# Two context tiles turned inside the last query head of a gated cross-attention block, with the query tensors laid out anew

### What is the reference?

```python
def attention(query, key, value, mask, wq, wk, wv, wo):     # key = value = ctx_4096 (8, 1500, 512)
    q = (query @ wq).reshape(bs, sq, 32, 128).transpose((0, 2, 1, 3))
    k = (key @ wk).reshape(bs, sk, 8, 1, 128)               # repeated for 4 query heads
    v = (value @ wv).reshape(bs, sk, 8, 1, 128)
    q = _apply_rope(q, 0)
    k = _apply_rope(k, 0)
    raw = jnp.einsum('bhqd,bhkd->bhqk', q, k) / scale
    attn = jax.nn.softmax(raw + mask, axis=-1)
    return jnp.einsum('bhqk,bhkd->bhqd', attn, v)...reshape(bs, sq, 4096) @ wo

x = x + tanh(g_xattn) * attention(layernorm(x), ctx_4096, ctx_4096, mask, wq, wk, wv, wo)
x = x + tanh(g_ffn) * top2_of_4_lora_experts(layernorm(x))
```

### What does the change do?

The query tensors of the high and low weights become one tensor for each of the two groups in flight, and the order of tensors in memory changes. `head_rows` is now the buffer of the even groups of queries, `q_rot` that of the odd ones, so that the last group lies in `q_rot`. The last pair of groups is unrolled on TensorE and VectorE. In the last head of the last group, TensorE turns context tile 0 ahead of the first quarter of the matmuls and tile 1 ahead of the third; ScalarE takes their high halves after the swap of the head before, and VectorE their low halves after its rotation. The last group is stored by the sync engine, behind the issue of the remaining six context loads, and GpSimd waits for that store ahead of its first low half of the keys. The order of C, V and K in the `first` tables is changed, and the value matmuls wait for the swap banks instead of the transposes for the query banks.

```diff
--- before.py
+++ after.py
@@ -71,8 +71,8 @@
     "turn": ("C0 C1 S0 S1 C2 C3 S2 S3 C4 C5 K00 S4 K01 S5 C6 C7 K02 K03 C8 C9 K10 K11 C10 C11 K12 K13 T0 T1 K20 K21 "
              "K22 PV0 K23 T2 V00 T3 V01 PV1 T4 PV2 V10 PV3 V11 T5 V20 V21 V30 V31 PV4 PV5"),
     "last": "S0 S1 S2 S3 S4 S5 O0 T0 T1 T2 PV0 T3 PV1 T4 PV2 T5 PV3 PV4 PV5 O1",
-    "first": ("C0 C1 C2 V00 C3 V01 C4 K00 C5 K01 K02 C6 K03 V10 C7 V11 C8 K10 C9 K11 C10 K12 C11 K13 V20 K20 K21 "
-              "K22 K23 V21 V30 V31"),
+    "first": ("C2 V00 C3 V01 C4 V10 C5 K00 C6 K01 V11 C7 K02 K03 C8 K10 C9 K11 C10 K12 C11 K13 V20 K20 K21 K22 "
+              "K23 V21 V30 V31"),
 }
 
 
@@ -83,7 +83,7 @@
              "V3 K2 out"),
     "pre": "exp0 swap0 exp1 swap1 Q K0 T0 T1 V4 T2 swap2 T3 wo0 T4 V5 T5 K1 K2 attn0 out",
     "last": "exp0 exp1 wo1 attn1 T0 T1 T2 T3 T4 T5 out wo2 attn2",
-    "first": "C0 C1 C2 C3 V0 C4 C5 C6 swap0 C7 V1 C8 C9 K0 C10 C11 swap1 Q K1 swap2 V2 K2 V3",
+    "first": "C2 C3 V0 C4 C5 C6 V1 C7 swap0 C8 C9 K0 C10 C11 swap1 Q K1 swap2 V2 K2 V3",
 }
 
 
@@ -95,7 +95,7 @@
     "turn": ("C0 C1 mask0 mask1 C2 C3 mask2 mask3 max0 C4 C5 mask4 mask5 max1 norm C6 C7 C8 C9 cos0 C10 C11 T0 sin0 rot0 "
              "inv cos1 T1 T2 T3 T4 Q V0 sin1 cos2 V1 rot1 sin2 T5 rot2 V2 V3 out"),
     "last": "mask0 mask1 mask2 max0 mask3 mask4 mask5 max1 norm inv O1 T0 T1 T2 T3 T4 T5 out",
-    "first": "C0 C1 C2 C3 V0 C4 C5 C6 cos0 sin0 C7 V1 rot0 C8 C9 C10 C11 cos1 sin1 rot1 Q cos2 sin2 V2 rot2 V3",
+    "first": "C2 C3 V0 C4 C5 C6 V1 C7 cos0 C8 sin0 C9 rot0 C10 C11 cos1 sin1 rot1 Q cos2 sin2 V2 rot2 V3",
 }
 
 
@@ -272,13 +272,13 @@
     std = sb("q_std", [ROWS, NTT])
     rstd = sb("q_rstd", [ROWS, NTT])
     xn = sb("q_xn", [ROWS, NTT, D])
+    wq_raw = sb("wq_raw", [P, 2, DC, GW])
+    wq_of = [[sb(f"wq{u}_{n}", [P, DC, GW], F32R) for n in ("hi", "lo")] for u in range(2)]
     xT = [sb(f"xT_{n}", [P, DC, TOK], F32R) for n in ("hi", "lo")]
-    wq_raw = sb("wq_raw", [P, 2, DC, GW])
-    wq_s = [sb(f"wq_{n}", [P, 2, DC, GW], F32R) for n in ("hi", "lo")]
     cos_t = sb("q_cos_t", [P, SQ])
     sin_t = sb("q_sin_t", [P, SQ])
     q_sine = sb("q_sine", [P, 2, B, SQ])
-    q_rot = [sb("q_rot", [P, B, REP, SQ]), shared.head_rows]
+    q_rot = [shared.head_rows, sb("q_rot", [P, B, REP, SQ])]
     xT_banks = shared.low_banks
     q_banks = ctx.enter_context(nc.psum_tensor("q_banks", [P, REP, BANK], F32))
 
@@ -358,7 +358,7 @@
         def wq_low(n, u):
 
             pool.wait_ge(wq_hi, n + 1)
-            nc.gpsimd.tensor_tensor(wq_s[1][:, u], wq_raw[:, u], f32(wq_s[0][:, u]), ALU.subtract).then_inc(wq_lo, 1)
+            nc.gpsimd.tensor_tensor(wq_of[u][1][:, :, :], wq_raw[:, u], f32(wq_of[u][0][:, :, :]), ALU.subtract).then_inc(wq_lo, 1)
 
         def two_groups(i, last):
             for u in range(2):
@@ -372,24 +372,24 @@
         for h in range(REP):
             head = slice(h * DH, (h + 1) * DH)
             pool.wait_ge(first_hi, h + 1)
-            nc.gpsimd.tensor_tensor(wq_s[1][:, 0, :, head], wq_raw[:, 0, :, head], f32(wq_s[0][:, 0, :, head]),
+            nc.gpsimd.tensor_tensor(wq_of[0][1][:, :, head], wq_raw[:, 0, :, head], f32(wq_of[0][0][:, :, head]),
                                     ALU.subtract).then_inc(first_lo, 1)
         with pool.Fori(0, pairs - 1) as i:
             two_groups(i, False)
         two_groups(pairs - 1, True)
 
-    def query_scalar(act):
+    def query_scalar(act, context_high):
         act.wait_ge(var_ready, 1)
         nc.scalar.activation(std[:, :], var[:, :], ACT.Sqrt).then_inc(std_ready, 1)
 
         def split_wq(n, u):
             act.wait_ge(wq_loaded[u], (n - u) * 8 + 16)
-            nc.scalar.activation(wq_s[0][:, u], wq_raw[:, u], ACT.Copy).then_inc(wq_hi, 1)
+            nc.scalar.activation(wq_of[u][0][:, :, :], wq_raw[:, u], ACT.Copy).then_inc(wq_hi, 1)
 
         for c in range(DC):
             head = slice(c * DH, (c + 1) * DH)
             act.wait_ge(wq_first[c], 16)
-            nc.scalar.activation(wq_s[0][:, 0, :, head], wq_raw[:, 0, :, head], ACT.Copy).then_inc(first_hi, 1)
+            nc.scalar.activation(wq_of[0][0][:, :, head], wq_raw[:, 0, :, head], ACT.Copy).then_inc(first_hi, 1)
             act.wait_ge(xT_banked, c + 1)
             nc.scalar.activation(xT[0][:, c, :], xT_banks[:, c, 0:TOK], ACT.Copy).then_inc(xT_hi, 1)
 
@@ -411,6 +411,9 @@
                                              q_banks[(1 - lo) * HALF:(2 - lo) * HALF, hh, 0:TOK], ACT.Copy).then_inc(q_swapped, 1)
                     if hh == 1 and not (first and u == 0):
                         store_group(i * 2 + (u - 1), 1 - u)
+                    if hh == REP - 2 and last and u == 1:
+                        for m in range(RING):
+                            context_high(m, m, m)
 
         def store_group(n, u):
 
@@ -422,9 +425,8 @@
         with act.Fori(1, pairs - 1) as i:
             two_groups(i, False, False)
         two_groups(pairs - 1, False, True)
-        store_group(HKV - 1, 1)
-
-    def query_tensor(pe):
+
+    def query_tensor(pe, context_transposes):
         pe.wait_ge(ident_ready, 1)
         for c in range(DC):
             for t in range(NTT):
@@ -434,7 +436,7 @@
                                          ident[0:ROWS, 0:ROWS])
             mm.then_inc(xT_banked, 1)
 
-        def two_groups(i):
+        def two_groups(i, last):
             for u in range(2):
 
                 pe.wait_ge(wq_lo, i * 2 + (u + 1))
@@ -444,19 +446,24 @@
 
                         pe.wait_ge(first_lo, hh + 1)
                     for c in range(DC):
+                        if last and u == 1 and hh == REP - 1 and c % 2 == 0:
+
+                            pe.wait_ge(q_free, HKV * REP + c // 2 + 1)
+                            context_transposes(0, c // 2, c // 2, c // 2)
                         if u == 0 and hh == 0:
 
                             pe.wait_ge(xT_lo, c + 1)
                         for n, (a, m) in enumerate(PASSES):
-                            mm = nc.tensor.matmul(q_banks[:, hh, 0:TOK], wq_s[a][:, u, c, hh * DH:(hh + 1) * DH],
+                            mm = nc.tensor.matmul(q_banks[:, hh, 0:TOK], wq_of[u][a][:, c, hh * DH:(hh + 1) * DH],
                                                   xT[m][:, c, :], start=(c == 0 and n == 0),
                                                   stop=(c == DC - 1 and n == len(PASSES) - 1))
                     mm.then_inc(q_ready, 1)
 
-        with pe.Fori(0, pairs) as i:
-            two_groups(i)
-
-    def query_vector(dve):
+        with pe.Fori(0, pairs - 1) as i:
+            two_groups(i, False)
+        two_groups(pairs - 1, True)
+
+    def query_vector(dve, context_low):
 
         dve.sem_inc(q_free, REP)
         dve.sem_inc(q_sined, REP)
@@ -501,11 +508,20 @@
                     nc.vector.tensor_tensor(q_rot[u][:, :, hh, :], bank, q_sine[:, s], ALU.add).then_inc(q_rotated, 1)
                     dve.wait_ge(q_rotated, i * heads2 + (n + 1))
                     dve.sem_inc(q_free, 1)
-
-        with dve.Fori(0, pairs) as i:
-            two_groups(i)
-
-    return query_sync, query_gpsimd, query_scalar, query_tensor, query_vector
+                    if hh == REP - 2 and last and u == 1:
+                        for m in range(RING):
+                            context_low(m, m, m)
+
+        with dve.Fori(0, pairs - 1) as i:
+            two_groups(i, False)
+        two_groups(pairs - 1, True)
+
+    def store_last(sp):
+
+        sp.wait_ge(q_rotated, HKV * REP)
+        sp.dma_start(q_dram[HKV - 1], q_rot[1][:, :, :, :].rearrange("p b h s -> p b (h s)")).then_inc(q_stored[1], 16)
+
+    return store_last, query_sync, query_gpsimd, query_scalar, query_tensor, query_vector
 
 
 def attention_part(nc, ctx, query, shared, cT, ctx_in, mask, wo, q_dram, inv_dram, attn_dram):
@@ -566,7 +582,7 @@
     def c_tile(m):
         return shared.c_slots[m % STAGE_RING]
 
-    query_sync, query_gpsimd, query_scalar, query_tensor, query_vector = query
+    store_last_queries, query_sync, query_gpsimd, query_scalar, query_tensor, query_vector = query
     block = ctx.enter_context(nc.Block())
 
     @block.sync
@@ -579,15 +595,16 @@
 
         for s in range(2):
             sp.sem_inc(attn_stored[s], 16)
-        load_q(0, 0)
-        sp.wait_ge(shared.q_stored[1], 16 * (HKV // 2 + 1))
         for m in range(STAGE_TILES, STAGE_RING):
             load_context(nc, sp, shared, ctx_v, 0, m)
-        load_q(0, 1)
+        load_q(0, 0)
         for m in range(STAGE_RING, NT):
 
             sp.wait_ge(t_ready, m - STAGE_RING + 1)
             load_context(nc, sp, shared, ctx_v, 0, m)
+        store_last_queries(sp)
+        sp.wait_ge(shared.q_stored[1], 16 * (HKV // 2 + 1))
+        load_q(0, 1)
 
         def store_attn(b, g):
 
@@ -656,6 +673,7 @@
             nc.gpsimd.tensor_tensor(k[1][:, c * SC:(c + 1) * SC], k_rot[:, s], f32(k[0][:, c * SC:(c + 1) * SC]),
                                     ALU.subtract).then_inc(k_lo, 1)
 
```

(24 more changed lines are left out.)

### What did one profiled run look like?

One profiled execution on the slowest core, in us unless ns is written; L12 is line 12 of the kernel. 1 busy time (PEld: TensorE's weight loads), 2 busy tenths in 40 slices (PEclk: granted clock), 3 DMA queues, 4 the chain that ended last, 5 costly groups with the idle time before them and its releaser, 6 DMA issues. The chain is left out here.

```text
span 2011.3 us, 32991 instructions
## 1 busy us (share of the span) xinstructions
PE 1980.4 (98%) x12404; PEld 1778.4 (88%) x12404; DVE 1234.9 (61%) x2639; ACT 1034.9 (51%) x1754; POOL 312.0 (16%) x227
## 2 busy tenths in 40 slices
PE   7999999999999999999999999999999999999998
PEld 7888999888999899988899988998899998999796
DVE  5755656666666666666666666666666666666544
ACT  5555546555555555555545555555544555455532
POOL 5511110111111111111111111110111111111200
PEclk9999999999999999999999999999999999999998
DMA  6711212111112212211211212221111112211270
GB/s 221 256 52 33 35 20 44 29 27 29 26 25 35 33 20 44 35 27 23 43 10 33 35 17 44 35 35 20 39 22 23 33 20 41 36 33 15 47 263 19
DMA packets 74903, 94.39 MB, mean 47 GB/s; under 512 B 22692, under 2 KB 49444, under 8 KB 74760
## 3 DMA queue, kind: packets, MB, share of 16 engines
q1 hardware_dynamic: 73608, 85.10, 20.5%
q10 hardware_dynamic: 1152, 7.34, 0.9%
HBM read 76.64 MB, written 15.77 MB: 46 GB/s over the span
## 5 line engine op out<-in xcount | busy, mean ns | idle before, releaser
L656 POOL TENSOR_TENSOR k_lo<-k_work,k_hi 128x500 fp32r<-128x500 f32 x192 | 244.6, 1286 | 1545.1 <-ACT k_hi L704 1545.1
L807 PE MATMUL low_banks<-wv_hi,cT_hi 128*125 128x256 f32 x1536 | 443.9, 289 | 0.0
L807 PE MATMUL low_banks<-wv_hi,cT_lo 128*125 128x256 f32 x1536 | 431.6, 281 | 0.0
L807 PE MATMUL low_banks<-wv_lo,cT_hi 128*125 128x256 f32 x1536 | 431.4, 281 | 0.0
L1018 DVE TENSOR_TENSOR pT<-t_banks,pT 125x448 fp32r<-125x448 f32 x384 | 236.3, 623 | 242.2 <-ACT pT L769 242.2
L993 DVE CUSTOM_DVE_ANT_0 prob<-low_banks,mask_t 112x500 f32<-112x500 f32 x384 | 258.8, 678 | 179.9 <-PE low_banks L831 176.9
L769 ACT ACTIVATE pT<-t_banks 125x448 fp32r<-125x448 f32 x384 | 205.2, 543 | 308.5 <-PE t_banks L843 307.5
L744 ACT ACTIVATE prob<-prob,neg_max 112x1500 f32<-112x1500 f32 x128 | 198.6, 1552 | 291.0 <-DVE neg_max L998 290.3
L791 PE MATMUL low_banks<-cT_hi,wk_hi 128*128 128x500 f32 x768 | 311.6, 406 | 0.0
L791 PE MATMUL low_banks<-cT_hi,wk_lo 128*128 128x500 f32 x768 | 298.4, 389 | 0.0
L791 PE MATMUL low_banks<-cT_lo,wk_hi 128*128 128x500 f32 x768 | 298.2, 388 | 0.0
(11 more groups left out here) (136 smaller groups left out, 2914.1 us busy)
## 6 DMA issues: line engine op xcount, KB each, us to landing
stage<-in_ctx_dram SPq DMA_DIRECT2D x72, 250.0 KB
attn_by_head<-attn SPq DMA_DIRECT2D x65, 112.0 KB, 1.7
wq_raw<-in_L_xattn_wq_dram SPq DMA_DIRECT2D x7, 1024.0 KB, 6.9
q_raw<-q_by_head SPq DMA_DIRECT2D x64, 112.0 KB, 5.0
inv_b<-inv_by_head SPq DMA_DIRECT2D x64, 112.0 KB, 5.1
head_rows<-in_ctx_dram SPq DMA_DIRECT2D x24, 250.0 KB
mask_t<-in_mask_BxSxS_ff_dram SPq DMA_DIRECT2D x16, 328.1 KB
stage<-in_L_xattn_wo_dram SPq DMA_DIRECT2D x4, 1024.0 KB, 6.6
```

The lines of the kernel that those rows point to most:

```text
L656: nc.gpsimd.tensor_tensor(k[1][:, c * SC:(c + 1) * SC], k_rot[:, s], f32(k[0][:, c * SC:(c + 1) * SC]), ALU.subtract).then_inc(k_lo, 1)
L807: mm = nc.tensor.matmul(sv_banks[0:ST, m % 2, t * PAIR:(t + 1) * PAIR], cT[a][:, d, tile * ST:(tile + 1) * ST], w[1][mv][:, d, g * DH:g * ...
```

### What were the times without the change?

| | |
|---|---|
| median of 3 runs | 2012.53 us (2012.43 to 2013.42) |
| the profiled execution | 2013.02 us, span 2011.3 us |
| TensorE busy | 1980.4 us, 98% of the span |
| VectorE, ScalarE, GpSimd busy | 1234.9, 1034.9, 312.0 us |
| queries, by the trace | last matmul issued at 94.99 us |
| first context tile turned | 99.15 us |

### What was predicted before the run?

Bound by TensorE and a hand-over from VectorE: 6.8 us less (3.4 gap and waits, 3.4 slow clock), 0.1 taken off for unrolled loops, so 2012.5 - 6.7 = 2005.8 us, between 2003.8 and 2008.7.

### What happened to the run time?

About level: a run takes 0.21% less time than it did.

The changed kernel takes 2008.41 us (median of 18 runs, 2006.92 to 2010.11) against 2012.65 us (18 runs, 2011.0 to 2013.87). The ratio is 0.9979, 95% interval 0.9973 to 0.9985: 4.2 us less. The profiled execution took 2007.16 us, its span is 2005.4 us. Runs of one kernel differ by 3 us, so the two profiles are compared by stretches, counted from where the last query head begins on TensorE (92.72 us before, 90.77 us after).

The account below looks back on a forecast made before the run.

Parts of the forecast that it names:

- the gap: Behind the last query matmul TensorE idles 3.79 us until VectorE finishes the last head's rotation; gap and waits worth 3.4 us.
- The step on the hand-over: From last query head to first context tiles and values: 5.4 us in place of 12.2, 6.8 us less.
- all later work hangs on TensorE and moves up by as much: All work behind the first context tiles and value groups starts sooner by the same 6.8 us.
- The clock: Granted clock of 0.52 behind the idle time costs 3.4 us; if it falls all the same, 2009.2 us.
- The early turn inside the head: Two of the four first context transposes go inside the last query head, taking 0.9 us there.
- The strongest way to slower: Last query store queues behind six context loads, GpSimd waits for it, scores stall 11 us: 2017 us; slower 0.02.

### Why was the prediction right, and what it missed?

The prediction said 2005.8 us, range 2003.8 to 2008.7; the kernel takes 2008.41 us, 4.2 us less than before and not 6.7. The direction and the range hold, the range by 0.3 us only; the gain was forecast 2.5 us too large. That it held owes something to luck: it rests on loads that move forward with TensorE, which the forecast neither named nor priced.

**Main cause.** The gain has two parts, and the first is worth nothing without the second. TensorE starts on the context sooner. And the context tiles 6 to 11 are loaded sooner, since the slots of tiles 6 to 8 no longer hold the last group of queries. Of the second the prediction said nothing, and it decides. With the loads alone held back behind the last query store again, and the early turn kept, the kernel takes 2013.65 us, no less than before (2012.65): the first context tiles are as early as in the changed kernel, and then TensorE waits 5.47 us for tile 6. With the early loads alone in the kernel before, the ratio is 0.9992 (0.9983 to 1.0001), and the first work that waits for no further load (the value product behind tile 11) begins 27.02 us behind the start of the last query head in place of 28.66. With both it begins at 24.17.

**What opened the gap.** The prediction said that TensorE idles 3.79 us because VectorE must finish the last rotation before the context's banks count as free. That is so, by one line: VectorE handed out the first credits of the context's bank rings (`t_free` and the others) only behind its whole query part, and the idle time ended with that line. The change hands them out ahead of it. The count of `q_free`, by which VectorE lets go of the query banks, was reached long before: in the kernel before, extra matmuls that wait for the same count as tile 0 began 0.2 us behind the last query matmul. And with the two tiles turned right behind the last head, all else changed, they begin without idle time. No run moves the credits alone.

**The step on the hand-over held in size.** It forecast two transposes within the last head for 0.9 us, a short wait of 0.8 and two pairs of transpose and values for 3.7, together 6.8 us saved. The trace has 0.87 us for the two transposes (3.31 us from tile 0 to the end of the last query matmul, of which the head's own 12 take 12 x 0.203 = 2.44), 0.8 us of wait (1.01 from the last query matmul to the next transpose, less its own 0.2), and 4.2 us for the pairs, in part since tile 3 came 0.29 us late from its load. By tile 4, 6.25 us were saved.

**The step that failed: "all later work hangs on TensorE and moves up by as much".** Between tile 4 and the value product behind tile 11, 1.8 us were given back. The kernel before already waited 0.31 and 0.63 us for the loads of tiles 9 and 11, so that its later work did not hang on TensorE alone. After the change TensorE meets the loads from tile 3 on. They bring 125 GB/s, 2.05 us for a tile of 250 KB: it waits 0.82, 0.75 and 0.58 us for tiles 6, 9 and 11, and tiles 3 to 6 come 2.03 to 2.11 us apart. That the loads take it was shown by splitting each load of 125 rows into one of 112 and one of 13: the DMA share from 95 to 98 us goes from 0.33 to 0.86, all waits for DMA go, that value product begins at 20.24 us in place of 24.17, and the kernel takes 2005.20 us, ratio 0.9964 (0.9950 to 0.9977). The Trainium skill, page "DMA: Bandwidth & Descriptors", section "Why a DMA increments its semaphore by 16 and not by 1", says that a transfer is spread over the largest number of engines, at most 16, that divides the slowest dimension of both sides. By that rule it is an estimate that 125 rows use 5 engines and 112 rows 16. The trace agrees: a share of 0.33 is close to 5/16 = 0.31.

**The clock: seen, but not worth what it was priced at.** The prediction put half of the gain, 3.4 us, to the granted clock, which was 0.52 for 6.9 us behind the gap. It did stay at 1.00 after the change. But with the gap of the kernel before filled by matmuls whose result is not used, so that the clock stayed at 1.00, tile 4 came only 2.4 us sooner and the value product behind tile 11 not at all (28.76 against 28.66), and the time was 2013.39 us, no less than before: tile 6 was loaded no sooner, and TensorE waited 1.70 us for it. What the clock is worth with the early loads in place no run shows by itself.

**The early turn inside the head was not what gained.** The prediction put its saving there, and in the gap that it closes. With the two tiles turned right behind the last head, all else changed, TensorE idles 3.1 us, and yet the value product behind tile 11 begins at 23.68 us and the kernel takes 2009.68 us, ratio 0.9984 (0.9975 to 0.9993), which cannot be told from 0.9979. The interleaving itself is worth 1.3 us by the medians, perhaps nothing. The credits that come ahead of the query part, and the order of the tables, remain as what brings TensorE forward; they were not taken apart.

**The strongest way to slower did not come.** The last store took 14.0 us in place of 6.5, and GpSimd, 27.69 us idle, ended its first low half of the keys only at 117.14 us. The scores that need it begin at 124.03 us, without a wait: 6.9 us of room. And counted from the last head, this low half begins no later than before (25.10 and 25.43 us), where it waited for its high half.

### What carries over to other kernels?

A hand-over can hang on one line: look at what ended the idle time, not at the buffer that seems to be in the way. Where a hand-over between two stages is shortened, list every chain that enters the next stage, compute and loads, and compare when each brings the first three or four pieces: the gain ends where the second chain takes over. Ask which buffer a load waits for, since here the reuse of one buffer held back more than the visible idle time of 3.8 us. A DMA share that stood still at 0.33 while TensorE waited was a sign that the form of the transfer (125 rows) and not the memory set its rate: with the rows split the DMA moved 247 GB/s from 95 to 98 us, where it had moved 128.

### What did the runs show of the hardware that was not expected?

- Matmuls of 448 columns in the query stage begin 0.207 us apart in some executions and 0.203 in others, at a granted clock of 1.00 in both and with either layout. That is 1.5 us over the stage, half of the 3 us by which runs of one kernel differ. What decides it stays open.
- After an idle time of 3.79 us the clock fell to 0.50 in all three profiles that have it (the kernel before, the same with the new layout alone, the same with the early loads alone); after one of 3.10 us, in the one profile that has it (the two tiles turned behind the last head), it stayed at 1.00. After the wait of 5.47 us for tile 6, with the loads held back, it fell to 0.50 too.
- Two transfers (112 and 13 rows) in place of one of 125 cost the sync engine 8.12 us of issue in place of 5.32 for the first six tiles, and yet the kernel was 3.2 us faster by the medians.
